# When the sixth group of expert weights is loaded: after two stages of the shared part, or after the gather too

**Trace summary.** How to read it: one execution, slowest core, us unless ns; L and a number is a source line. 1 busy time by engine, 2 the same in 40 slices (tenths; PEclk the granted TensorE clock), 3 DMA queues, 4 the chain that set the end, 5 groups by cost and what they waited for, 6 DMA issues and landing times.

```text
span 1408.0 us, 24791 instructions
## 1 busy us (share of the span) xinstructions
PE 1350.0 (96%) x8292; PEld 1108.4 (79%) x8292; DVE 993.7 (71%) x2519; ACT 611.3 (43%) x1497; POOL 566.9 (40%) x466
## 2 busy tenths in 40 slices
PE   8999999999999999899999999999999999985995
PEld 7788888888888888788887888888888888863664
DVE  5788888888888888865454565765765666874226
ACT  4555555555555555642323333433433434441332
POOL 3776656565656565802104232222222212313222
PEclk9999999999999999999999999999999999987998
DMA  6000000000000200120000200200200002777994
GB/s 190 1 12 1 13 0 11 0 11 0 11 0 11 66 0 1 21 70 1 0 1 0 76 8 16 76 9 16 75 8 15 8 9 53 203 260 227 282 266 135
DMA packets 67952, 76.16 MB, mean 54 GB/s; under 512 B 14189, under 2 KB 55173, under 8 KB 67877
## 3 DMA queue, kind: packets, MB, share of 16 engines
q1 hardware_dynamic: 56533, 58.36, 14.3%
q10 hardware_dynamic: 8560, 12.36, 3.0%
q0 software_dynamic: 2784, 4.46, 1.6%
HBM read 66.22 MB, written 8.95 MB: 53 GB/s over the span
## 4 chain that ended last, share of the span: by engine, by line
PE 83%; DVE 6%; ACT 4%; issue 3%; DMA 2%; another core or an unknown queue 1%; POOL 0%; SPq 0%; DVEq 0%; ACTq 0%; POOLq 0%
PE ps L1857 43%; PE ps L2003 9%; PE ps L1958 6%; PE ps L2040 4%; PE ps L1964 2%; PE ps L2225 2%; PE ps L1978 2%; PE ps L1974 2%; PE ps L1975 2%; DMA wo<-in_L_attn_wo_dram 1%; PE ps L2215 1%; PE ps L2452 1%; PE ps L2138 1%; PE ps L2374 1%; PE ps L2139 1%
## 5 line engine op out<-in xcount | busy, mean ns | idle before, releaser
L860 ACT ACTIVATE probs<-ps,nm 128x128 f32<-128x128 f32 (+3 forms) x256 | 135.4, 529 | 198.7 <-DVE nm L1277 198.7
L717 POOL TENSOR_TENSOR qk<-q,ksb 128x512 f32<-128x512 f32 x64 | 85.7, 1340 | 306.2 <-ACT q L978 214.6
L2003 PE MATMUL ps<-kT,qT 128*128 128x128 f32 (+3 forms) x512 | 159.3, 434 | 3.2 <-ACT probs L860 3.2
L1209 DVE TENSOR_TENSOR prod<-ps,rope_sb 128x1024 f32<-128x1024 f32 x128 | 155.5, 1217 | 7.3 <-PE ps L1857 7.3
L557 POOL TENSOR_TENSOR qT<-prod 64x512 f32<-64x512 f32 x64 | 82.0, 1281 | 140.5 <-DVE prod L1209 133.3
L1187 DVE TENSOR_TENSOR pT_low<-ps,pT 128x384 fp32r<-128x384 f32 (+2 forms) x256 | 104.8, 451 | 44.4 <-ACT pT L794 44.4
L1277 DVE CUSTOM_DVE_ANT_0 ps<-ps,causal 128x128 f32<-128x128 f32 (+3 forms) x256 | 122.7, 500 | 3.1 <-PE ps L2003 3.0
L557 POOL TENSOR_TENSOR kT<-prod 64x512 f32<-64x512 f32 x64 | 82.1, 1282 | 70.2 <-DVE prod L1209 64.8
L1857 PEld LDWEIGHTS ps<-kvo,qn 128*128 128x128 f32 x768 | 100.8, 192 | 8.6 <-DVE qn L1187 3.9
L1331 DVE SCALAR_TENSOR_TENSOR acc<-ps,rinv,acc 128x256 f32<-128x256 f32 x256 | 106.0, 476 | 2.1 <-issue 2.1
L794 ACT ACTIVATE pT<-ps 128x384 fp32r<-128x384 f32 (+2 forms) x256 | 84.9, 415 | 51.4 <-PE ps L2040 51.3
(11 more groups left out here) (303 smaller groups left out, 3046.9 us busy)
## 6 DMA issues: line engine op xcount, KB each, us to landing
eg<-in_L_ffn_w_gate_dram SPq DMA_DIRECT2D x16, 704.0 KB
eg<-in_L_ffn_w_up_dram SPq DMA_DIRECT2D x16, 704.0 KB
ed<-in_L_ffn_w_down_dram ACTq DMA_DIRECT2D x10, 640.0 KB
ksb<-ks_dram SPq DMA_DIRECT2D x16, 256.0 KB, 3.3
ed<-in_L_ffn_w_down_dram SPq DMA_DIRECT2D x6, 640.0 KB
rows_dram<-rows ACTq DMA_DIRECT2D x4, 640.0 KB, 7.7
acc<-in_L_attn_x_dram SPq DMA_DIRECT2D x4, 512.0 KB
wq_in<-in_L_attn_wq_dram SPq DMA_DIRECT2D x8, 256.0 KB, 2.9
```

The source lines that it names most:

```text
L717: nc.gpsimd.tensor_tensor(qk[:], q3[:], ksb[b % 2][:], ALU.mult).then_inc(qk_ready, 1)
L860: nc.scalar.activation(probs[hh][:, off:off + (i + 1) * P], ps[:, BS + i % 2, 0:(i + 1) * P], ACT.Exp, bias=nm[:, hh, i:i + 1], scale=-1.0 ...
L1209: nc.vector.tensor_tensor(prod[parity][w][:], ps[:, BA:BA + 2, :], rope[:, w:w + 1, :].broadcast_to([P, 2, T]), ALU.mult).then_inc(product ...
L2003: pe.matmul(ps[:, bank, 0:(i + 1) * P], qT[:, hh, b, i * P:(i + 1) * P], kT[:, hh, b, 0:(i + 1) * P], start=True, stop=True).then_inc(scor ...
```

**Timings so far.**

| what | us |
|---|---|
| median of three runs (lowest, highest) | 1401.04 (1400.85, 1401.22) |
| profiled execution, its own time | 1409.79 |
| profiled execution, span | 1408.0 |
| PE busy | 1350.0 (96%) |
| DVE busy | 993.7 (71%) |
| ACT busy | 611.3 (43%) |
| POOL busy | 566.9 (40%) |
| rows' indices ready (`gidx`) | 1261.04 |
| gather of the rows, issues of 16 DMAs | 1261.35 to 1281.34 |
| first expert gate/up product starts | 1285.75 |
| seventh group's first load issued | 1288.38 |
| sixteenth group's loads issued | 1354.23 to 1360.36 |

**Reference program.**

```python
x = layernorm(x + L0_attn(x)); x = layernorm(x + L0_ffn(x)); x = layernorm(x + L1_attn(x))
scores = softmax(x @ gate_w.T); topk_w, topk_i = top_k(scores, 6)
buf = zeros((64, 33, 256)).at[flat_i, slot].set(x[token_ids])   # the first 32 tokens of each expert
g = einsum('ech,ehi->eci', buf, w_gate)       # w_gate, w_up: (64, 256, 176)
u = einsum('ech,ehi->eci', buf, w_up)
y = einsum('eci,eih->ech', silu(g) * u, w_down)                 # w_down: (64, 176, 256)
shared = silu(x @ sw_gate) * (x @ sw_up) @ sw_down              # 352 wide
out = layernorm(x + sum of the slots' y * weight + shared)
```

**Change tried.** The sync engine waits until all sixteen gathers have landed before it issues the sixth group's loads. As it issues in order, every later load also stands behind this wait.

```diff
             load_down(4)
             wait_rows(sp, 2)
             sp.wait_ge(gate4_ready, 2 * FT1)
+            wait_gathered(sp, range(4))
             load_experts(5)
             for s in range(RING, GROUPS):
                 sp.wait_ge(gu4_ready, s - RING + 1)
```

**After the run.** The kernel now needs 0.62% more time.

| what | before | after |
|---|---|---|
| median, us (lowest, highest) | 1401.04 (1398.29, 1401.55) | 1409.18 (1407.39, 1409.65) |
| profiled execution, its own time | 1409.79 | 1407.39 |
| span of the profiled execution | 1408.0 | 1405.6 |

The change makes the kernel slower: ratio 1.0062, 95% interval 1.0049 to 1.0075, or 8.1 us by the medians. One more execution of the changed kernel took 4677.58 us and is left out as disturbed. The two profiled executions say the opposite of the medians, by 2.4 us. That contradiction is the main lesson of this case.

A forecast was written before the change was run, and what follows sets the result against it. The prediction took TensorE's start of the expert stage and the expert weight stream, side by side, as the bound. It summed -8.5 us at the head and +7 at the stream to about -1.5: 1399.5 us, range 1394 to 1405.

The forecast's parts named there:

- 8.5 us won at the head: Start of the expert stage on TensorE: without ScalarE's hold-up it begins at about 1277 us instead of 1285.7.
- The hold-up comes from the weights' traffic: ScalarE's copy of `acc`, ready at 1274.03, started at 1284.19: a transfer it needs, probably instructions, was held behind the weights.
- The stream ends between 1371 and 1375: Expert weight stream: eleven groups instead of ten, with the scatters, are 25.1 MB after 1283.5 us, ending in that range.
- 7 us given back: End of the expert stage: TensorE, early by 8 us, waits for the stream, losing 7 us of the gain.
- the head's gain: The 8.5 us forecast from an earlier start of the expert stage on TensorE.
- The idle stretch at 1283 to 1288.4: DMA engines nearly idle before the change while the queue waited for the first product; forecast to hold the sixth group.
- TensorE waits at the last group: Last gate/up product: TensorE should wait for weights and run it at 1372 to 1375 us, against 1374.37 before.
- The strongest way to slower: ScalarE's hold-up stays or moves under the burst from 1283; stream 3 to 4 us late. Slower by over 0.2%: 0.21.

**Why the prediction was wrong.**

**The main cause.** The change makes the kernel 8.1 us slower because it moves 2.16 MB of expert weights out of the gather's time, when the DMA engines have room, into a stretch where they are full; the weights of the tenth to sixteenth groups then land late and TensorE waits. Between 1265 and 1283 us the DMA engines move 5.61 MB in a typical execution of before (profiled again, at 1399.31 us) and 2.35 MB after: 3.26 MB less (the sixth group's, and the first of the seventh's). From there on both run full, before at 286 GB/s to 1358 us and after at 289 to 1368, and 3.26 MB at 286 GB/s are 11.4 us. In the typical execution of before the weights landed ahead of their products, by 13.1 us for the tenth group, 6.7 for the fourteenth and 1.8 for the sixteenth (at 1361.90). After the change the tenth group's landed 15.0 us later than that (1332.78 instead of 1317.73) and the sixteenth's 9.8 us later (1371.69), and both products began 0.1 us behind the landing. At the end 9.8 us less the 1.7 us of spare time used up are the 8.1 us. Why the delay is 15.0 us at the tenth group and 9.8 at the last, and not 11.4 at both, stays open. Between the ninth and the sixteenth product before takes 39.1 us and after 47.4: 5.7 us of waits for weights, and 2.6 us that go with the lower clock after the first long wait (granted clock 0.50, the lower of its two levels, from 1334.0 to 1340.6; a shared product of twelve matmuls took 3.98 us there and 2.92 in the typical trace of before).

**Shown by experiment.** With the sixth group's loads put back ahead of the wait alone the kernel took 1400.96 us against 1400.37. With the change kept and 2.16 MB taken from the seventh and eighth groups it took 1401.59 against 1399.24, so 5.8 of the 8.1 us went. With the same amount taken from the last two groups it took 1408.00 against 1400.37, since these come behind the first groups that are late.

Point by point:

- *The expert stage starts at about 1277 instead of 1285.7: 8.5 us won at the head.* This step failed. The changed kernel did start at 1274.95, but so does the kernel before: profiled again it started at 1274.53. The 10 us for which ScalarE's copy stood still happened in the profiled execution of before and in none of the timed ones compared here (highest 1402.89). The table said so: that execution took 1409.79 us and the median was 1401.04, a difference of 8.75, nearly the hold-up's 8.5 on the path. The prediction subtracted a gain from a median that did not contain the loss.
- *The hold-up comes from the weights' traffic.* Not shown. Profiled again, the kernel before had the same loads beside the gather, without a hold-up. Nor was the missing thing a recorded transfer of instructions: in the first profile none ran between 1262.55 and 1286.18 us, and the DMA engines had been idle since 1282.85 when the copy started at 1284.19. What ScalarE lacked stays open. The Trainium skill, "Runtime: NRT & Kernel Launch", section "Instruction fetch mechanics", says that each sequencer streams its instructions by DMA in 16 KiB blocks; the profile has such transfers (45 of 0.74 MB in all, 16 KB each), the same number in both profiles of before, and none of them falls into this wait.
- *The stream ends between 1371 and 1375, and TensorE, waiting for it, runs the last product at 1372 to 1375: 7 us given back.* The stream's end came out: the last weights landed at 1371.69 and the product started at 1371.78, 0.2 us ahead of its range. But 7 us is its distance from a product moved up by the head's gain. In a typical execution of before the last product starts at 1363.67, so the stream costs 8.1 us and nothing stands against it. The idle stretch at 1283 to 1288.4, counted as room for the sixth group, was there only because of the hold-up.
- *TensorE waits at the last group.* It waited from the tenth to the fourteenth (5.7 us in all), and the first wait was followed by a lower clock, which the sum had left out.
- *The strongest way to slower, 1405 us.* Its condition, a hold-up that stays, was not met; the stream alone gave 1409.18, outside the range of 1394 to 1405. Against the profiled execution the forecast was 1.5 us less and 2.4 was measured, which is why the trace alone would have seemed to confirm it.

On the two queues the Trainium skill, "DMA: Bandwidth & Descriptors", section "Queues, rings and completion order", says that a DMA engine takes turns between the queues that have work, packet by packet. The trace after does not contradict it: from 1313 to 1343 us the sync engine's queue moved 4.23 MB and ScalarE's 3.42 MB, so the down weights of later groups took 40% of the engines' time while the tenth and the eleventh group's products waited for their weights.

**What to carry to other kernels.**

Compare the profiled execution's own time with the median before pricing anything from its trace: a surplus of 8.75 us with one wait of that size is a wait that the median does not hold, and it must not be sold as a gain. A load that ran beside a half-idle gather cost nothing here, although the rows gathered meanwhile came up to 5 us later, because they were needed later still; moved behind the gather, into a stream that is full to its end, it cost its bytes' time less the time by which the weights had been ahead of their products. And a cut or an earlier load helps only if it lies ahead of the consumer that waits.

**What the runs showed of the hardware.**

An engine can stand still for 10 us in one execution of a kernel and not in others: one profile of before has it, the second has not, with the same instructions and the same loads beside the gather. With the weights' loads beside it, the second quarter of the gather landed 16.9 us after the gather's first issue instead of 11.9. With all late weights on one queue the DMA engines moved 244 GB/s (1313 to 1343 us), with two queues 281, at the same reported share of about 1.09. After TensorE had waited 2.2 us for weights in the changed kernel its granted clock was 0.50 from 1334.0 to 1340.6 us, the lower of the two levels of 1.2 and 2.4 GHz, and the products behind the wait took 36% to 81% longer (3.98 for 2.92 us, 1.94 for 1.07). Not every such wait does that: with the down weights on the sync queue, waits of 2.96 and 3.55 us left the clock at 1.00 from 1330 to 1350, and only with a third, of 3.45 us, did it fall, to a mean of 0.52 from 1350 to 1360.
